# Idle TensorE products of the identity in four waits of the first item of a fused attention, Mamba and expert kernel

## The chip, the cores and the metric

The kernel runs on one core of a Trainium2 chip, as one program. The metric is device time in microseconds (us) for one execution, and the number to forecast is the median of several executions. Engines are named as in the profile: PE is TensorE (PEld its weight loads), DVE is VectorE, ACT is ScalarE, POOL is GpSimd, SP is the engine that issues most transfers.

## The reference

Eight items go through three layers. Everything is f32 at the boundary.

```python
# 1. token mixing, x: (64 features, 256 positions, 4 heads) per item
q, k, v = (proj(x, W, b) for W, b in qkv)            # 64 -> 64 per head
ew, ek = exp(w_bias * local_mask), exp(k)
y = sigmoid(q) * (ew @ (ek * v)) / (ew @ ek)
h = layernorm(y @ out_w + out_b + flatten(x))        # 256 rows of 256
h = concatenate([h, txt])                            # 384 rows of 256
# 2. Mamba on x2 = layernorm(h): widen to 2 x 512, convolve by 4 taps, silu -> u
dbc = u @ W_x; delta = softplus(dbc[:, :16] @ W_dt + b_dt)
state = state * exp(delta * A) + delta * u * B[t]    # 16 states, a scan over 384 steps
y = (sum over states of state * C[t] + u * D) * silu(z)
h = h + layernorm(x2 + y @ W_out)
# 3. two rounds of 8 experts (2 of 4 groups, 1 of 2 in each) on layernorm(h)
z = z + sum over e of combine[:, e] * (silu(zn @ w1[e].T) @ w2[e].T)
```

## The kernel before

Each engine runs one list of stages, written out by hand as text: `START` holds the stages of the first item (and the beginning of the second), `PERIOD` those that repeat for each later item. A `+` or `-` behind a stage moves it an item on or back. `order(engine)` walks that text, and each engine's loop issues what the stage says, in that order; semaphores join the engines. Items overlap: while DVE, ACT and POOL scan one item's states, PE multiplies for the experts of the item before. In the first item no earlier item is there to overlap with, and PE has only that item's own products between waits.

The first item's opening goes as follows, with the stages' names in the tables. PE multiplies `project.0` to `project.3` (q, k, v), then `mix.0` and `mix.1` (the two sums over positions). DVE makes y of them (`tok_y`), PE turns it (`turn_mixed`, L471), ACT copies it out of PSUM (`ytt`), and PE multiplies by `out_w` and adds the residual through identity blocks (`mix_out`, L479 and L482). DVE normalizes twice (`tok_stats`, `tok_norm`, `tok_x2`). PE turns the result (`turn_x2`, L491), ACT copies it (`x2t`), and PE widens it in four blocks (`widen_x.0` to `.3`, tiles X2T and WIN). ACT applies the first tap to each (`tap`, L663), DVE the other three (`conv`, L865), ACT the silu (`u`). PE then makes `dbc` (tiles U and WX), ACT copies it (`dt`), PE multiplies for `delta` (tiles DT and WDT), DVE splits B and C into three bf16 parts (`bc`, L879 to L887). After that come the softplus, `widen_z` (the gate, again X2T and WIN) and the scans (L939).

Between these stages DVE also reads each staged block of the expert weights for its largest value: `w1_max.0` to `w1_max.7` (L1063). The blocks come through three buffers (HH); SP issues `w1_load.n` (L429) when `w1_max` has finished with the block that lay there three loads before. In DVE's list `w1_max.3` stands behind `tok_norm`, `w1_max.4` to `.7` behind `tok_x2`, and `conv.0` behind these.

An f32 product on PE appears as two MATMUL rows, each with its own weight load; a turn of a 128x128 block appears as one. Waits of PE's stages that matter here:

```python
elif stage == "turn_mixed":
    pe.wait_ge(weights_in[0], ALL_LATER[0])
    pe.wait_ge(yt_made, LB * i + LB)
...
elif stage == "turn_x2":
    kb, = k
    pe.wait_ge(x2_made, i + 1)
...
elif stage == "dbc":
    pe.wait_ge(u_made, M * i + M)
```

`weights_in[0]` counts four early transfers, IDENT (the 128x128 identity) among them. `MP` is a PSUM tensor of four banks; its first two take the scans' input from DVE later in the item.

Of the kernel before, what the change touches and what calls it, by code (L numbers as in the profile page):

```python
# [13 lines left out]
P = 128  # L14
# [155 lines left out]
def order(engine):  # L170

    units = [(unit, 0) for unit in START[engine].split()]
    units += [(unit, period) for period in range(FIRST, B + 3) for unit in PERIOD[engine].split()]
    for unit, period in units:
        item = period + unit.count("+") - unit.count("-")
        stage, *index = unit.strip("+-").split(".")
        if 0 <= item < B:
            yield stage, tuple(int(n) for n in index), item


def fusion_kernel(nc, x, txt, w_qkv, w_res, w_bias_t, mask_t, out_w, rows, w_in, chan, w_x, w_dt, w_out,
                  w_route, norm_w, w1, w2, ident, pick, lower, rows_c, out):
    with ExitStack() as ctx:
        def sb(name, shape, dt=F32):
            return ctx.enter_context(nc.sbuf_tensor(name, shape, dt))

        def pb(name, shape):
            return ctx.enter_context(nc.psum_tensor(name, shape, F32))

        def sem(name):  # L190
            return ctx.enter_context(nc.semaphore(name))
# [26 lines left out]
        IDENT = sb("IDENT", [P, P])  # L218
# [67 lines left out]
        MP = pb("MP", [P, 4, 512])  # L286
        DB = MP[:, 0:2, :].rearrange("p b n -> p (b n)")[:, 0:HM * T]

        def y_out(c):
            return YP[:, c // 2 % 2, c % 2 * D:(c % 2 + 1) * D]  # L290

        def mamba_out(tb):
            return MP[:, tb % 2, 0:D]

# [31 lines left out]
        weights_in = [sem(f"weights_in{n}") for n in range(3)]  # L326
# [52 lines left out]
        ALL_LATER = [16 * len(group) for group in LATER]  # L379
# [58 lines left out]
        def _(pe):  # L438
# [3 lines left out]
            pe.wait_ge(tokens_in, ALL_TOKENS)  # L442
            pe.wait_ge(prepared, 1)
            for stage, k, i in order("PE"):
                if stage == "project":
                    r, = k
                    if i and r:
# [26 lines left out]
                elif stage == "mix_out":  # L474
                    pe.wait_ge(ytt_copied, i + 1)
                    for tb in range(LB):
                        own = slice(tb * P, (tb + 1) * P)
                        for kb in range(KB):
                            nc.tensor.matmul(MP[:, 3, tb * D:(tb + 1) * D], YTT[:, kb, own], OW[:, kb, :],  # L479
                                             start=(kb == 0), stop=False)  # L480
# [56 lines left out]
                elif stage == "y_add":  # L537
                    n, = k
# [8 lines left out]
                elif stage == "mamba_out":  # L547
# [7 lines left out]
                    for m in range(M):  # L555
                        nc.tensor.matmul(mamba_out(tb), SZ[:, m, own], WOUT[:, m, :], start=(m == 0), stop=False)  # L556
                    for kb in range(KB):
                        mm = nc.tensor.matmul(mamba_out(tb)[:, kb * P:(kb + 1) * P], X2T[:, i % 2, kb, own], IDENT[:, :],
                                              start=False, stop=(kb == KB - 1))
# [23 lines left out]
                elif stage == "up":  # L583
                    n, half = k
# [13 lines left out]
                elif stage == "down":  # L598
                    n, tb = k
# [175 lines left out]
        def _(dve):  # L775
# [27 lines left out]
            for stage, k, i in order("DVE"):  # L803
# [148 lines left out]
                elif stage == "out_stats":  # L952
                    tb, = k
                    dve.wait_ge(mamba_projected, TB * i + tb + 1)
                    link(v.bn_stats(STAT_B[:, tb, :], mamba_out(tb)))
                    v.bn_aggr(MV_B[:, 0, tb, :], STAT_B[:, tb, :]).then_inc(var3, 1)
                    dve.wait_ge(var3, TB * i + tb + 1)
# [293 lines left out]
```

## Time and profile before

| what | us |
|---|---|
| median of three runs | 1714.91 |
| lowest and highest of them | 1710.92, 1716.37 |
| the profiled execution's own time | 1711.41 |
| its span, first to last instruction | 1709.6 |

The times are those of whole executions. The profile describes one further execution, whose span is 1.8 us shorter than its own time and which lies 3.5 us under the median. Durations below are read from that one execution; its clock has its origin at its first instruction. The granted clock is the share of 2.4 GHz that PE was given: 1.00 or, at 1.2 GHz, 0.50.

### The profile page before, as it was taken

To read this page: it belongs to the slowest core of one execution; us is meant where nothing else is said; L and a number is where in the kernel's file an instruction comes from. 1 tells how busy PE (TensorE), PEld (TensorE's weight loads), DVE (VectorE), ACT (ScalarE), POOL (GpSimd) and SP (SyncE) were. 2 spreads that over 40 slices of the span, in tenths; PEclk is the share of its full clock that TensorE was granted. 3 is DMA by queue.
4 is the path that set the end of the run, shared out by engine and by line. 5 is a ranking of instruction groups with operands and counts; after the bars stand their busy time and mean duration, and the time that the engine had idled before them with its cause. 6 is when DMAs were issued, how large, how long until landed. Compare 5 with 4: busy or idle time off the path is not lost. (4 is left out here: it accounts for less than half of the span.)

```text
span 1709.6 us, 24171 instructions
## 1 busy us (share of the span) xinstructions
PE 1531.2 (90%) x8696; PEld 1078.4 (63%) x8696; DVE 1369.0 (80%) x2117; ACT 1097.9 (64%) x1727; POOL 855.6 (50%) x490
## 2 busy tenths in 40 slices
PE   6476789999989999899989999999989999789989
PEld 4243456666766666666766666666766676567767
DVE  5999779897999779897899779997999779864232
ACT  1783288665976489665986389665976388653342
POOL 0196237562665437562676427562675427662121
PEclk7798899899989999899999999899989999999999
DMA  7231016450463315550463316550463306540000
GB/s 271 85 110 55 16 24 139 102 107 21 93 142 77 70 31 128 115 107 21 91 145 81 66 28 134 113 107 21 93 142 74 67 20 136 117 100 10 1 1 10
DMA packets 46148, 139.62 MB, mean 82 GB/s; under 512 B 5690, under 2 KB 26684, under 8 KB 45900
## 3 DMA queue, kind: packets, MB, share of 16 engines
q0 software_dynamic: 16128, 88.09, 26.1%
q1 hardware_dynamic: 29900, 49.99, 9.4%
q8 instruction: 69, 1.13, 0.3%
q14 instruction: 51, 0.42, 0.1%
HBM read 46.44 MB, written 3.54 MB: 29 GB/s over the span
## 5 line engine op out<-in xcount | busy, mean ns | idle before, releaser
L440 PE MATMUL YP<-W,HH 128*128 128x256 f16 (+1 forms) x3840 | 628.4, 315 | 7.3 <-POOL HH L1168 5.5
L440 PEld LDWEIGHTS YP<-W,HH 128*128 128x128 f16 (+1 forms) x3840 | 509.5, 135 | 98.1 <-POOL HH L1168 12.0
L440 PE MATMUL HP<-ZNT,W 128*128 128x384 f16 x3072 | 552.6, 332 | 11.4 <-ACT HF L738 9.5
L1129 POOL TENSOR_TENSOR ST<-ST,CB 128x1536 f32<-128x1536 f32 x128 | 449.4, 3511 | 94.9 <-DVE ST L939 94.3
L939 DVE TENSOR_TENSOR_SCAN ST<-DA,MP 128x768 f32<-128x768 f32 x256 | 448.1, 1751 | 19.8 <-ACT DA L712 5.1
L1168 POOL TENSOR_TENSOR HH<-HF,HH 128x768 f16<-128x768 f32 x128 | 218.0, 1730 | 461.1 <-DVE HF L1011 461.1
L440 PEld LDWEIGHTS HP<-ZNT,W 128*128 128x128 f16 x3072 | 301.2, 99 | 227.1 <-issue 29.9
L712 ACT ACTIVATE DA<-DEL,CHAN 128x383 f32<-128x383 f32 x512 | 270.7, 602 | 51.3 <-DVE ST L939 50.5
L926 DVE TENSOR_TENSOR MP<-DU,MP 128x768 f32<-128x768 f32 x256 | 245.1, 957 | 15.6 <-PE MP L440 3.6
L738 ACT ACTIVATE HH<-HP,UNSCALE 128x384 f32<-128x384 f32 x256 | 142.6, 578 | 169.5 <-PE HP L440 88.0
L1058 DVE SCALAR_TENSOR_TENSOR Z<-YP,COMB,Z 128x256 f32<-128x256 f32 x384 | 166.9, 475 | 82.1 <-PE YP L440 81.3
L738 ACT ACTIVATE HF<-HP,UNSCALE 128x384 f32<-128x384 f32 x256 | 142.9, 577 | 72.9 <-PE HP L440 71.8
L1138 POOL DMA_DIRECT2D U<-ST x112 | 99.9, 892 | 83.6 <-DMA U<-ST 66.5
L1011 DVE TENSOR_SCALAR HF<-HF,HSCALE 128x768 f32<-128x768 f32 x128 | 96.7, 766 | 53.0 <-ACT HH L747 53.0
L747 ACT ACTIVATE HH<-HF,HSCALE 128x768 f16<-128x768 f32 x128 | 119.8, 936 | 19.2 <-PE YP L440 15.9
L738 ACT ACT_TABLE_LOAD x86 | 110.3, 1283 | 16.7 <-PE YP L440 15.3
L440 PE MATMUL MP<-X2T,WIN 128*128 128x384 f32 x244 | 92.3, 508 | 7.6 <-ACT SZ L697 4.5
L440 PE MATMUL MP<-BC,PICK 128*128 128x384 bf16 x128 | 43.5, 340 | 52.3 <-DVE MP L926 52.3
L712 ACT ACT_TABLE_LOAD x66 | 84.7, 1283 | 1.2
L440 PEld LDWEIGHTS MP<-X2T,WIN 128*128 128x128 f32 x244 | 45.8, 196 | 35.7 <-ACT SZ L697 6.4
L865 DVE SCALAR_TENSOR_TENSOR ST<-MP,CHAN,ST 128x383 f32<-128x383 f32 (+2 forms) x87 | 52.3, 614 | 17.7 <-ACT ST L663 15.6
L440 PEld LDWEIGHTS MP<-BC,PICK 128*128 128x128 bf16 x128 | 13.0, 102 | 79.7 <-DVE MP L926 74.0
(205 smaller groups left out, 1330.2 us busy)
## 6 DMA issues: line engine op xcount, KB each, us to landing
U<-ST POOLq DMA_DIRECT2D x112, 768.0 KB, 6.2
CB<-rows_c SPq DMA_DIRECT2D x128, 192.0 KB, 3.1
HH<-in_w SPq DMA_DIRECT2D x24, 512.0 KB, 4.7
out_h<-Z SPq DMA_DIRECT2D x8, 384.0 KB, 2.5
X<-in_x SPq DMA_DIRECT2D x8, 256.0 KB, 3.5
W<-in_w SPq DMA_DIRECT2D x4, 512.0 KB, 9.3
H<-in_txt SPq DMA_DIRECT2D x8, 128.0 KB, 3.6
WIN<-in_w_in SPq DMA_DIRECT2D x1, 1024.0 KB, 6.8
```

The costliest lines, as they stand in the source:

```text
L440: return nc.tensor.matmul(out_, lhsT, rhs, start=(k == 0), stop=(k == n - 1))
L712: ins = a.activation(DA[:, n % DAS, m, 1:], DEL[:, m, 1:], ACT.Exp, scale=CHAN[:, m, C_A + s:C_A + s + 1])
L738: a.activation(to, HP[:, fb % 2, 0:T], ACT.Silu, scale=UNSCALE[:, 0:1]).then_inc(silued, 1)
L747: a.activation(HS[:, 0, own, :], HF[:, own, :], ACT.Copy, scale=HSCALE[:, 0:1]).then_inc(hi_made, 1)
L865: ins = v.scalar_tensor_tensor(out=CONV[:, m, j:], in0=xin[:, 0:T - j], scalar=CHAN[:, m, TAPS - 1 - j:TAPS - j], in1=CONV[:, m, j:], op0= ...
L926: v.tensor_tensor(DB.rearrange("p (m t) -> p m t", m=HM), DU[:, own, :], MP[:, 2, 0:T].unsqueeze(1).to_broadcast([P, HM, T]), ALU.mult).th ...
L939: v.tensor_tensor_scan(wide(ST[:, s % RING, own, :]), wide(DA[:, n % DAS, own, :]), DB, 0.0, ALU.mult, ALU.add).then_inc(scanned, 1)
L1011: v.tensor_scalar(HF[:, own, :], HF[:, own, :], HSCALE[:, 0:1], None, ALU.mult).then_inc(h_scaled, 1)
L1058: v.scalar_tensor_tensor(out=z[:, tb, :], in0=y_out(c), scalar=COMB[:, n // E, tb, n % E:n % E + 1], in1=z[:, tb, :], op0=ALU.mult, op1=AL ...
L1129: g.tensor_tensor(ST[:, s % RING], ST[:, s % RING], CB[:, n % CBS, :].unsqueeze(1).to_broadcast([P, M, T]), ALU.mult).then_inc(hc_made, 1)
L1138: g.dma_start(Y[:, :, :], ST[:, s % RING], accum_op=ALU.add).then_inc(y_summed, 16)
L1168: g.tensor_tensor(HS[:, 1, own, :], HF[:, own, :], HS[:, 0, own, :], ALU.subtract).then_inc(low_made, 1)
```

## The change

PE alone gets new instructions, in the first item alone. Ahead of four stages, and ahead of the waits in them, it multiplies the identity by itself into the first 128 columns of MP's first bank: 9 times before `turn_mixed`, 20 before `turn_x2.0`, 12 before `dbc`, 4 before `widen_z.0`. Nothing reads the products. The order tables and the other engines' instructions are as before.

```diff
+        IDLE = MP[:, 0, 0:P]
+        BUSY = {("turn_mixed", ()): 9, ("turn_x2", (0,)): 20, ("dbc", ()): 12, ("widen_z", (0,)): 4}
...
             for stage, k, i in order("PE"):
+                if i == 0 and (stage, k) in BUSY:
+                    pe.wait_ge(weights_in[0], ALL_LATER[0])
+                    for n in range(BUSY[stage, k]):
+                        nc.tensor.matmul(IDLE, IDENT[:, :], IDENT[:, :], start=True, stop=True)
```

On PE, from `mix.1` to `turn_x2`, before the change (L440 is a helper that issues most products, EK and EWT the operands of `mix`, SG y, OW and WRES those of `mix_out`; in these rows an f32 product counts once):

```order
L440 MATMUL MP<-EK,EWT 128x512 x2
L471 MATMUL MP<-IDENT,SG 128x128 x4
L479 MATMUL MP<-OW,EK 128x256 x2
L482 MATMUL MP<-WRES,X 128x64 x4
L479 MATMUL MP<-OW,EK 128x256 x2
L482 MATMUL MP<-WRES,X 128x64 x4
L491 MATMUL MP<-IDENT,EK 128x128 x3
```

The same place of PE with the change, where the added lines move the line numbers (L440 is now L444, L471 is L479, L479 is L487, L482 is L490, L491 is L499, and L452 is the idle product):

```order
L444 MATMUL MP<-EK,EWT 128x512 x2
L452 MATMUL MP<-IDENT 128x128 x9
L479 MATMUL MP<-IDENT,SG 128x128 x4
L487 MATMUL MP<-OW,EK 128x256 x2
L490 MATMUL MP<-WRES,X 128x64 x4
L487 MATMUL MP<-OW,EK 128x256 x2
L490 MATMUL MP<-WRES,X 128x64 x4
L452 MATMUL MP<-IDENT 128x128 x20
L499 MATMUL MP<-IDENT,EK 128x128 x3
```

Nine products now stand between `mix.1` and the turn of y, and twenty between `mix_out` and the turn of x2; the rest keeps its order.

On PE, from the last block of `widen_x` to `widen_z.0`, before the change (U and WX are the operands of `dbc`, DT and WDT those of `delta`):

```order
L440 MATMUL YP<-X2T,WIN 128x384 x2
L440 MATMUL MP<-U,WX 128x384 x4
L440 MATMUL MP<-DT,WDT 128x384
L440 MATMUL HP<-DT,WDT 128x384
L440 MATMUL YP<-DT,WDT 128x384 x2
L440 MATMUL MP<-X2T,WIN 128x384 x2
```

And with the change:

```order
L444 MATMUL YP<-X2T,WIN 128x384 x2
L452 MATMUL MP<-IDENT 128x128 x12
L444 MATMUL MP<-U,WX 128x384 x4
L444 MATMUL MP<-DT,WDT 128x384
L444 MATMUL HP<-DT,WDT 128x384
L444 MATMUL YP<-DT,WDT 128x384 x2
L452 MATMUL MP<-IDENT 128x128 x4
L444 MATMUL MP<-X2T,WIN 128x384 x2
```

Twelve products stand between `widen_x.3` and `dbc`, four between `delta` and `widen_z.0`.

## Rows read from the trace of the kernel before

**Rows 1.** The page: span, then busy time, share and instructions of each engine.

```profile
span 1709.6 us, 24171 instructions
...
PE 1531.2 (90%) x8696; PEld 1078.4 (63%) x8696; DVE 1369.0 (80%) x2117; ACT 1097.9 (64%) x1727; POOL 855.6 (50%) x490
```

**Rows 2.** Timeline of PE, first 60 us: start, us, work, idle before and releaser.

```profile
19.95 0.63 PE L471 MATMUL MP<-IDENT,SG 128*128 128x128 f32 x4 [3.55 <-DVE SG L823]
21.27 1.84 PE L479 MATMUL MP<-OW,EK 128*128 128x256 f32 x4 [0.69 <-ACT EK L647]
...
34.82 0.90 PE L491 MATMUL MP<-IDENT,EK 128*128 128x128 f32 x3 [6.70 <-DVE EK L852]
...
36.94 2.93 PE L440 MATMUL MP<-X2T,WIN 128*128 128x384 f32 x4 [0.58 <-ACT X2T L653]
...
43.42 1.45 PE L440 MATMUL YP<-X2T,WIN 128*128 128x384 f32 x4
49.42 4.24 PE L440 MATMUL MP<-U,WX 128*128 128x384 f32 x8 [4.55 <-ACT U L670]
...
58.89 2.77 PE L440 MATMUL MP<-X2T,WIN 128*128 128x384 f32 x4 [1.82 <-DVE DU L893]
```

**Rows 3.** Windows: length, busy PE, PEld, DVE, ACT, POOL; granted clock, DMA, GB/s.

```profile
14.80:21.40 6.60, 2.36 (x9) 0.94 (x8) 6.46 (x8) 0.60 (x1) 0.00 (x0) 1.00 1.03 415
21.60:28.10 6.50, 6.50 (x24) 5.67 (x22) 1.58 (x2) 0.00 (x0) 0.00 (x0) 0.50 0.89 349
34.80:41.90 7.10, 6.50 (x14) 3.98 (x15) 5.03 (x5) 1.65 (x3) 1.82 (x1) 0.50 0.79 249
42.10:48.80 6.70, 2.77 (x9) 1.33 (x7) 6.45 (x12) 4.57 (x7) 0.00 (x0) 1.00 0.32 109
49.00:52.20 3.20, 2.77 (x5) 1.56 (x6) 3.20 (x4) 0.37 (x1) 0.00 (x0) 0.50 0.35 86
52.40:55.60 3.20, 2.63 (x8) 1.23 (x7) 1.58 (x5) 0.90 (x2) 0.38 (x1) 1.00 0.96 352
...
113.80:117.00 3.20, 3.20 (x7) 1.75 (x6) 3.11 (x4) 2.45 (x3) 2.71 (x1) 0.50 0.56 180
```

**Rows 4.** Timeline of DVE, 13 to 55 us.

```profile
13.71 0.18 DVE L859 CAST PICK<-PICKF 128x32 bf16<-128x32 f32 x1 [3.02 <-DMA PICKF<-in_pick]
...
28.22 0.76 DVE L829 BATCH_NORM_STATS2 STAT_T<-MP 128x6 f32<-128x256 f32 x2 [5.04 <-PE MP L482]
...
34.68 2.33 DVE L1063 TENSOR_REDUCE WMAX<-HH 128x2 f32<-128x1024 f32 x2
...
40.30 1.22 DVE L1063 TENSOR_REDUCE WMAX<-HH 128x2 f32<-128x1024 f32 x1 [1.76 <-DMA HH<-in_w]
41.44 1.91 DVE L865 SCALAR_TENSOR_TENSOR ST<-MP,CHAN,ST 128x383 f32<-128x383 f32 x3
...
54.21 0.55 DVE L879 CAST BC<-MP 32x384 bf16<-32x384 f32 x1 [1.52 <-ACT DT L675]
```

**Rows 5.** Timeline of ACT, 34 to 66 us.

```profile
39.91 0.67 ACT L663 ACTIVATE ST<-MP,CHAN 128x384 f32<-128x384 f32 x1 [3.02 <-PE MP L440]
...
61.80 0.49 ACT L697 ACTIVATE SZ<-MP 128x384 f32<-128x384 f32 x1
```

**Rows 6.** Timeline of SP's queue, 20 to 40 us: issues of transfers.

```profile
33.59 2.66 SPq L429 DMA_DIRECT2D HH<-in_w  x2
```

**Rows 7.** Timeline of PE near the end, products of the idle ones' shape (L558).

```profile
1537.11 0.61 PE L558 MATMUL MP<-IDENT,X2T 128*128 128x128 f32 x4
1537.56 1.89 PE L556 MATMUL MP<-WOUT,SZ 128*128 128x256 f32 x8
```

**Rows 8.** Timeline of PE, 105 to 145 us: a wait, and the second item's `mix_out`.

```profile
112.42 0.34 PE L440 MATMUL MP<-BC,PICK 128*128 128x384 bf16 x1 [3.34 <-DVE MP L926]
...
141.11 1.13 PE L479 MATMUL MP<-OW,EK 128*128 128x256 f32 x4 [0.19 <-ACT EK L647]
...
143.83 1.00 PE L482 MATMUL MP<-WRES,X 65*128 65x64 f32 x8
```

## The prediction

> **What bounds the kernel now.** The profiled execution took 1711.41 us, 1.8 more than its span [rows 1]. PE is busy 90% of it, mostly with the experts of later items, but the change touches only the first 60 us, so I read that stretch alone: first PE's timeline for its waits, then the granted clock in windows laid between those waits, then the engine that each wait ends on.
>
> PE waits at the four edited places: 3.55 us before the turn of y at 19.95, 6.70 before the turn of x2 at 34.82, 4.55 before `dbc` at 49.42, 1.82 before `widen_z.0` at 58.89 [rows 2]. The clock shows 1.00 until 21.4 and 0.50 from 21.6; 0.50 up to 41.9 and 1.00 from 42.1; 1.00 up to 48.8 and 0.50 from 49.0; 1.00 again from 52.4 [rows 3]. So `mix_out` (21.27 to 28.12), most of `widen_x` and most of `dbc` ran at 1.2 GHz.
>
> Who waits for these products matters more than their speed. DVE sat 5.04 us until `mix_out` ended and began its statistics at 28.22: there PE ends last [rows 4]. `conv.0` began at 41.44 straight behind `w1_max.7` (40.30 plus 1.22), which had waited 1.76 us for a staged block of weights: there a transfer ends last. `bc` began at 54.21 after DVE had waited 1.52 for the copy of `dbc`: PE again.
>
> **The change, part by part.** It adds 45 products, 90 MATMUL rows, all in waits. Their shape stands in one place of the trace: four rows of L558 take 0.45 us from start to next start at a clock of 1.00 [rows 7], so a product costs 0.225 us, and I double that, 0.45, at 0.50. Nine cost 2.0 us (4.1 at half clock), twenty 4.5 (9.0), twelve 2.7 (5.4), four 0.9 (1.8).
>
> The added wait on IDENT's transfers costs nothing: PICKF, which SP issues behind them, had landed by 13.71 [rows 4], and the first products are due at 19.95 - 3.55 = 16.40.
>
> *First wait.* The clock is 1.00 there [rows 3], so nine products run from 16.4 to 18.4 and leave 1.55 us of the wait open. What can be won is `mix_out` at full clock. The second item's `mix_out`, the same 24 rows, ran from 141.11 to 144.83, 3.72 us [rows 8]; the first item's took 28.12 - 21.27 = 6.85. That bounds the term by 3.1 us. At the other end it is nothing, if the clock falls at 21.5 as before. Between them: the clock fell 5.1 us after PE's last product before the wait (16.40 to 21.5), 4.0 us after it at the third wait (44.87 to 48.9), and by at most 4.7 after it in a later wait of 3.34 (109.08 to 113.8) [rows 2, 3, 8]. Products that end 2.0 us later would by 4.0 to 5.1 us put the fall at 22.4 to 23.5, that is 0.9 to 2.0 us of `mix_out` at full clock. Each such us does 6.85 / 3.72 = 1.84 us of the slow work and saves 0.84: 0.8 to 1.7 us. I take 1.0, toward the lower end, since nothing shows that the fall must move at all. The four turns at 19.95 are the only other work in the gap. The Trainium skill, TensorE: Matmul & The Clock Gate, section Part 4: PE-mode transpose, says that turns do not count as busy for the clock as products do. By that rule the gap runs from 18.4 to 21.27 without a break, the clock falls soon after, and the term stays between nothing and 1.7; the turns at 34.82, behind which the clock stayed at 0.50 to 41.9, agree with the rule without proving it.
>
> *Second wait.* PE enters it at half clock. `dbc` brought the clock up after 2.9 us of unbroken work (49.42 to 52.3), `widen_x` after 5.1 (36.94 to 42.0) [rows 2, 3]. So 6.4 to 11.3 of the twenty products run slowly and the others fast: 2.9 + 3.1 = 6.0 us, or 5.1 + 2.0 = 7.1, against a wait of 6.70. At worst the turn of x2 is 0.4 us late, and the reader, `conv.0`, had 41.44 - 40.58 = 0.86 us to spare behind the first tap [rows 4, 5]. Then `widen_x` runs fast, which is what the twenty are worth, and it is worth nothing: `conv.0` waits for `w1_max.7`, whose block SP issued as the second of two at 33.59 to 36.25 [rows 6], once `w1_max.4` (the first of two from 34.68) was done. Neither that issue nor its 4 us of transfer looks at `widen_x`. I take 0.
>
> *Third wait.* With `widen_x` at full clock (four rows in 1.45 us at 43.42), its 16 rows end some 5.8 us after 36.94, near 42.7, and the twelve products near 45.4. `dbc` still waits for `conv` and stays at 49.42. An open wait of 4.0 us is left, close to the 4.55 in which the clock fell [rows 2]. So `dbc` starts slow again: 0. If it did not, its eight rows would take 2.9 us in place of 4.24, and DVE, which idled 1.52 there, would pass on 1.3: the upper bound.
>
> *Fourth wait.* Four products fit into 1.82 us at either clock. `widen_z.0` now ends at 61.66, and ACT reads it at 61.80 without having idled [rows 2, 5]. Faster wins nothing: 0.
>
> Of `mix_out` alone a saving reaches DVE, and it goes on to everything behind it (the three blocks' maxima that stand ahead in DVE's list were done 5.04 us before 28.22). I let it reach the end whole; no row shows that, so it is an upper bound as well. Sum: 1.0 + 0 + 0 + 0. The profiled execution would go from 1711.4 to 1710.4; the median lies 3.5 above it, so **1713.9**.
>
> **Rivals.** *The clock holds through all of `mix_out`.* 3.1 us, 1711.8. For it: only 1.55 us of the first wait stays open, less than half of the 3.34 to 4.55 us that lost the clock. The Trainium skill, TensorE: Matmul & The Clock Gate, section Why this matters for your kernels, has short gaps keep the clock and long ones lose it, which would make this the outcome. Against it: turns and the 0.69 us wait for ACT's copy follow, and PE's products resume only 2.9 us after the idle ones end.
>
> *It holds there, and before `dbc` too.* 3.1 + 1.3 = 4.4 us, 1710.5. Against it: the 4.0 us left open in the third wait.
>
> *Nothing moves.* The clock falls at 21.5, the faster `widen_x` is not waited for: 1714.9. For it: that execution would do all that the change can do and not save a microsecond.
>
> *The twenty overrun.* If the clock does not rise under them they take 9.0 us against 6.70; less the 0.86 to spare `conv.0` is 1.4 us late: 1716.3. It turns to a loss once more than 13.6 of the twenty run slowly (0.45 n + 0.225 (20 - n) over 7.56). Against it: `dbc` raised the clock in 2.9 us with products of the same height.
>
> **How the numbers follow.** Chances: forecast 0.40, nothing moves 0.22, held through `mix_out` 0.24, held at `dbc` too 0.05, overrun 0.09. About 0.3%, 5.1 us, is what a measurement of this kernel can tell from no change, and no case reaches it by itself: the largest gain is 4.4 and the loss 1.4. The three runs of before span 5.45 us, half of it 2.7. The range takes that below the held case and above the one in which nothing moves: 1709.1 to 1717.6; the two cases outside of these, together 0.14, lie inside it as well. Faster by over 0.3% needs a held case and medians that fall well: 0.08 of the 0.29 there, 0.03 of the rest, together 0.11. Slower: 0.05, mostly the overrun with an unlucky median. Same: 0.84.
>
> **What would show it.** Right: idle products of about 0.11 us a row from 16.4 to 18.4; a clock of 0.50 for at least part of `mix_out`; a clock of 1.00 before 34.8 and a `widen_x` near 5.5 us, with `conv.0` still straight behind `w1_max.7`; `dbc` still slow. Wrong: `mix_out` in 3.7 us with DVE's statistics at 25; idle products that end after 34.82 or after the other waits; `conv.0` behind ACT's tap in place of the weights; or a lead at 28.22 that is gone when the scans start.

## The result, and the profile after

The changed kernel took 1703.05 us (median of seven runs, 1699.55 to 1714.48), against 1713.78 for seven runs of the kernel before: a ratio of 0.9944, with an interval of 0.9924 to 0.9963. It is 0.56% faster, and lies below the forecast range of 1709.1 to 1717.6.

The profiled execution is one of the seven and their slowest, 1714.48. So its rows can say what the added products do in the opening, but not where the 10 us went by which the median fell. The page, with the columns of [rows 1]:

```profile
span 1712.7 us, 24351 instructions
...
PE 1541.9 (90%) x8786; PEld 1089.2 (64%) x8786; DVE 1367.8 (80%) x2117; ACT 1098.7 (64%) x1727; POOL 856.3 (50%) x490
```

PE has 90 MATMUL rows and 90 weight loads more and is busy 10.7 us longer; the busy times of the other engines move by 1.2 us at most. PE's timeline of the opening answers to [rows 2] (L452 is the idle product):

```profile
16.17 2.17 PE L452 MATMUL MP<-IDENT 128*128 128x128 f32 x18
20.62 0.63 PE L479 MATMUL MP<-IDENT,SG 128*128 128x128 f32 x4 [2.29 <-DVE SG L831]
21.94 2.07 PE L487 MATMUL MP<-OW,EK 128*128 128x256 f32 x4 [0.69 <-ACT EK L655]
...
28.82 6.05 PE L452 MATMUL MP<-IDENT 128*128 128x128 f32 x40
35.74 0.55 PE L499 MATMUL MP<-IDENT,EK 128*128 128x128 f32 x3 [0.87 <-DVE EK L860]
...
42.52 2.84 PE L452 MATMUL MP<-IDENT 128*128 128x128 f32 x24
49.95 5.49 PE L444 MATMUL MP<-U,WX 128*128 128x384 f32 x8 [4.59 <-ACT U L678]
```

The clock, in windows as in [rows 3]:

```profile
14.80:21.30 6.50, 4.17 (x26) 2.97 (x24) 6.01 (x8) 0.53 (x3) 0.00 (x0) 1.00 1.02 408
21.50:28.70 7.20, 6.76 (x24) 6.04 (x24) 2.36 (x3) 0.39 (x1) 0.00 (x0) 0.50 0.88 332
28.90:31.50 2.60, 2.60 (x14) 2.60 (x14) 2.30 (x8) 0.00 (x0) 0.92 (x2) 0.50 0.38 104
31.80:35.70 3.90, 3.07 (x28) 2.88 (x26) 3.68 (x12) 0.00 (x0) 1.06 (x2) 1.00 0.10 14
```

And DVE, as in [rows 4]:

```profile
29.13 0.76 DVE L837 BATCH_NORM_STATS2 STAT_T<-MP 128x6 f32<-128x256 f32 x2 [5.27 <-PE MP L490]
...
40.82 1.22 DVE L1071 TENSOR_REDUCE WMAX<-HH 128x2 f32<-128x1024 f32 x1 [1.52 <-DMA HH<-in_w]
41.95 1.91 DVE L873 SCALAR_TENSOR_TENSOR ST<-MP,CHAN,ST 128x383 f32<-128x383 f32 x3
```

The nine products fit and leave 2.29 us open; the clock still falls near 21.4 and `mix_out` runs slowly to 29.0. The twenty bring the clock up near 31.6 and fit. `conv.0` starts straight behind `w1_max.7` as before. The opening of this execution is the forecast's rival "nothing moves", and it took about what that rival says. Its later items do not run as before, though, as the experiments show.

### The profile page after: what moved, and what is told of

Its sections match the earlier page's. It is cut to its first block and busy times, and to the rows that moved or that the text cites. A ratio compares the mean times of both kernels' runs of the same rounds, so it can differ in the third digit from the quotient of the medians.

```text
span 1712.7 us, 24351 instructions
## 1 busy us (share of the span) xinstructions
PE 1541.9 (90%) x8786; PEld 1089.2 (64%) x8786; DVE 1367.8 (80%) x2117; ACT 1098.7 (64%) x1727; POOL 856.3 (50%) x490
## 5 line engine op out<-in xcount | busy, mean ns | idle before, releaser
L444 PE MATMUL YP<-W,HH 128*128 128x256 f16 (+1 forms) x3840 | 628.9, 315 | 9.6 <-POOL HH L1176 6.6
L444 PEld LDWEIGHTS YP<-W,HH 128*128 128x128 f16 (+1 forms) x3840 | 509.6, 135 | 101.1 <-POOL HH L1176 13.7
L444 PE MATMUL HP<-ZNT,W 128*128 128x384 f16 x3072 | 556.3, 333 | 10.9 <-ACT HF L746 9.2
L444 PEld LDWEIGHTS HP<-ZNT,W 128*128 128x128 f16 x3072 | 302.4, 100 | 229.2 <-issue 33.3
L444 PE MATMUL MP<-X2T,WIN 128*128 128x384 f32 x244 | 92.8, 510 | 6.2 <-ACT SZ L705 5.0
L444 PE MATMUL MP<-BC,PICK 128*128 128x384 bf16 x128 | 43.4, 339 | 51.3 <-DVE MP L934 51.3
L444 PEld LDWEIGHTS MP<-X2T,WIN 128*128 128x128 f32 x244 | 46.1, 198 | 33.6 <-ACT SZ L705 6.4
L873 DVE SCALAR_TENSOR_TENSOR ST<-MP,CHAN,ST 128x383 f32<-128x383 f32 (+2 forms) x87 | 52.3, 614 | 18.3 <-ACT ST L671 16.2
L444 PEld LDWEIGHTS MP<-BC,PICK 128*128 128x128 bf16 x128 | 13.0, 101 | 77.4 <-DVE MP L934 71.6
## 6 DMA issues: line engine op xcount, KB each, us to landing
CB<-rows_c SPq DMA_DIRECT2D x128, 192.0 KB, 3.1
```

The costliest lines, as they stand in the source:

```text
L444: return nc.tensor.matmul(out_, lhsT, rhs, start=(k == 0), stop=(k == n - 1))
L873: ins = v.scalar_tensor_tensor(out=CONV[:, m, j:], in0=xin[:, 0:T - j], scalar=CHAN[:, m, TAPS - 1 - j:TAPS - j], in1=CONV[:, m, j:], op0= ...
```

## The experiments

Ratios are to runs of the kernel before on the same chip, with their 95% intervals; "instructions" are the added MATMUL and weight-load rows, four to a product. Items are numbered from 0, the first. Theories are named in the expectations by letter: A, that the gain comes from the opening alone; B, that spells of half clock in later items fall elsewhere; C, that any instruction more in PE's stream is what counts; D, that what counts is that the program is longer; E, formed on the way, that the added instructions move PE's instruction blocks against a transfer that is waited for.

**The parts of the change.** The same kernel again, and its places apart:

```diff
-        BUSY = {("turn_mixed", ()): 9, ("turn_x2", (0,)): 20, ("dbc", ()): 12, ("widen_z", (0,)): 4}
+        BUSY = {("turn_mixed", ()): 9}                        # first
+        BUSY = {("turn_x2", (0,)): 20}                        # second
+        BUSY = {("dbc", ()): 12, ("widen_z", (0,)): 4}        # last
```

> The changed kernel once more, for a trace of one of its quicker executions: the profiled one took 1714.5 us, the median of seven was 1703.1. Theory A, the opening: the whole gain arises before the first scan; a quick execution then starts its first scan (72.5 before) some 8 to 11 us earlier and the items' periods from first scan to first scan are as before (166, then 190.5 to 195.7). Theory B, later clock spells: the first scan moves by 4.4 us at most, and the rest of the gain, 5 to 9 us, lies in the periods of the later items, where the half-clock stretches (7 to 10 us per item before) are shorter. Both expect a median of 1700 to 1706.

> Only the nine products before turn_mixed. Theory A: they are the only ones whose saving reaches DVE, so most of the gain stays: 1702 to 1706. Theory B: the later items follow whatever moves the opening against the clock, so a gain is possible here too, but it need not be that of the whole change; with mix_out held alone 1709 to 1711.

> Only the twenty before turn_x2. By the working of the prediction they speed widen_x, which nothing waits for: 1712 to 1715 under theory A. Theory B gives no fixed number; a change of over 3 us would speak for it, or for a path through widen_x that the prediction missed.

> Only the twelve before dbc and the four before widen_z.0. Without the twenty before turn_x2, widen_x ends near 44.9, the open wait before dbc shrinks from 4.55 to about 2 us and the clock may hold: up to 1.3 us, 1712 to 1714 under theory A. Theory B: as for the others, more than 3 us is possible in either direction.

Measured: again 0.9950 (0.9932 to 0.9968); first 0.9958 (0.9944 to 0.9973); second 0.9941 (0.9921 to 0.9961); last 0.9937 (0.9917 to 0.9956). Each part alone gains about as much as all, so the gains don't add up. The second and the last part, which the forecast priced at nothing, gain most. In the profiled execution of "second" the first scan began at 73.9 us against 72.5 in the kernel before, and the whole was still done in 1701.75. What this part gains it gains behind the opening: theory A falls.

The profiled execution of "again" took 1699.19, and its opening went the other way than the one shown above. PE:

```profile
17.10 2.17 PE L452 MATMUL MP<-IDENT 128*128 128x128 f32 x18
20.11 0.63 PE L479 MATMUL MP<-IDENT,SG 128*128 128x128 f32 x4 [0.84 <-DVE SG L831]
21.42 1.13 PE L487 MATMUL MP<-OW,EK 128*128 128x256 f32 x4 [0.69 <-ACT EK L655]
...
24.15 1.00 PE L490 MATMUL MP<-WRES,X 65*128 65x64 f32 x8
```

Its clock, one window, and then DVE:

```profile
16.50:33.30 16.80, 12.52 (x94) 11.08 (x92) 14.50 (x28) 1.45 (x3) 3.38 (x5) 1.00 0.84 308
```

```profile
25.26 0.76 DVE L837 BATCH_NORM_STATS2 STAT_T<-MP 128x6 f32<-128x256 f32 x2 [1.91 <-PE MP L490]
...
38.31 1.91 DVE L873 SCALAR_TENSOR_TENSOR ST<-MP,CHAN,ST 128x383 f32<-128x383 f32 x3
```

Here the clock holds, `mix_out` takes 3.73 us (21.42 to 25.15), and the lead of 28.22 - 25.26 = 2.96 us at the statistics is still 3.13 at `conv.0` (41.44 - 38.31) and 2.8 at the first scan (72.5 - 69.7). The forecast's "held" rival is real, in some executions, and is worth 3 us against the kernel before. Against the changed kernel's execution of 1714.48, shown above, the lead is 3.87 us at the statistics and 4.6 at the first scan (74.27 - 69.68), of 15 in all:

```profile
74.27 1.75 DVE L947 TENSOR_TENSOR_SCAN ST<-DA,MP 128x768 f32<-128x768 f32 x1
...
69.68 1.75 DVE L947 TENSOR_TENSOR_SCAN ST<-DA,MP 128x768 f32<-128x768 f32 x1
```

Of the six profiled executions with nine or more full products in the first wait, four ran all of `mix_out` at full clock; of the twelve without, none did.

**No work, little work, work elsewhere.** The new code without a product; one product; one in each place; all 45 behind PE's last stage:

```diff
+        BUSY = {}                                             # empty
+        BUSY = {("turn_mixed", ()): 1}                        # one
+        BUSY = {("turn_mixed", ()): 1, ("turn_x2", (0,)): 1, ("dbc", ()): 1, ("widen_z", (0,)): 1}   # ones
...
+            for n in range(45):                               # tail, with BUSY = {}
+                nc.tensor.matmul(IDLE, IDENT[:, :], IDENT[:, :], start=True, stop=True)
```

> The changed source with an empty table, so PE's instructions are those of before: the null test. All theories expect 1712 to 1715 and a ratio whose interval holds 1. Its trace is a second one of before: theory B (what later items lose depends on where the clock stands when they wait) expects periods of 190 to 196 us in another order than in the first trace. If this kernel came out near 1704, the difference would not be the products at all.

> A single product, 0.2 us, before turn_mixed. It can't hold the clock. Theory A and theory B by way of the opening's clock: no change, 1712 to 1715. Theory C, that any instruction more in PE's stream, or the moved code behind it, is what counts: 1702 to 1707, as with each of the four parts.

> One product in each of the four places. No clock is held by 0.2 us of work: A and B expect 1712 to 1715. Theory C expects 1702 to 1707.

> The same 45 products, all behind PE's last stage, where they run while DVE makes the last additions and the output is stored. Nothing ahead moves, only the program is as long as the changed one. Theories A and B: 1712 to 1716. A theory D, that the program's length moves where things lie in memory: 1702 to 1707.

Measured: empty 1.0000 (0.9982 to 1.0017); one 0.9989 (0.9974 to 1.0004); ones 0.9977 (0.9964 to 0.9991); tail 1.0037 (1.0020 to 1.0055). A program that is longer at its end gains nothing: in the profiled execution of "tail" the time from the first scan of item 0 to that of item 7 is 1325.2 us, against 1325.1 in the kernel before, and what follows takes 318.2 in place of 311.9. So theory D falls. Theory C, which expected 1702 to 1707, missed with "one" (1710.72) and "ones" (1709.07). Four products that take 0.9 us of PE's time in all gain 0.23% even so: their work can hardly be it, and theory E was formed on this.

What it rests on is queue q8 of the page, which fetches instructions: 69 packets in the kernel before, 70 after, one for every 256.9 recorded PE instructions on average (17,729, waits included, over 69 in the kernel before; the expectation below says 256.6). An item of the middle has 2182 such instructions, 8.5 blocks, so a block falls at about the same place in every second item. In the kernel before this place is the last transfer that sums a scan's states (U<-ST, L1138; 768 KB, adding in SBUF), for which DVE's gate waits. The DMA view there, for item 4, in which the gate is late, and item 5, in which it isn't (columns: packets, MB, share; the last row ends with the us from issue to landing):

```profile
q0 software_dynamic: 156, 0.79, 48.6%
q8 instruction: 1, 0.02, 0.7%
...
U<-ST POOLq DMA_DIRECT2D x1, 768.0 KB, 7.2
...
q0 software_dynamic: 144, 0.79, 64.1%
...
U<-ST POOLq DMA_DIRECT2D x1, 768.0 KB, 5.8
```

Timelines of POOL and DVE at these two places, and what PE does behind the gate:

```profile
949.36 3.44 POOL L1129 TENSOR_TENSOR ST<-ST,CB 128x1536 f32<-128x1536 f32 x1 [0.94 <-DVE ST L939]
961.10 1.83 DVE L951 TENSOR_TENSOR SZ<-U,SZ 128x768 f32<-128x768 f32 x2 [2.15 <-DMA U<-ST]
962.99 3.19 PE L556 MATMUL MP<-WOUT,SZ 128*128 128x256 f32 x8 [1.90 <-DVE SZ L951]
...
1143.33 3.44 POOL L1129 TENSOR_TENSOR ST<-ST,CB 128x1536 f32<-128x1536 f32 x1 [1.56 <-DVE ST L939]
1152.95 1.83 DVE L951 TENSOR_TENSOR SZ<-U,SZ 128x768 f32<-128x768 f32 x2 [0.63 <-DMA U<-ST]
1154.83 1.99 PE L556 MATMUL MP<-WOUT,SZ 128*128 128x256 f32 x8 [0.38 <-DVE SZ L951]
```

From the end of POOL's last product to the start of the gate (called the delay below) it is 961.10 - 952.80 = 8.3 us with the fetch and 1152.95 - 1146.77 = 6.2 without. Of the 2.1 us between them 1.5 pass in the transfer itself (7.24 against 5.77 from issue to landing); for the rest it is issued later, behind the transfer before it. PE's wait behind it grows from 0.38 to 1.90, and `mamba_out`'s first eight rows then take 3.19 in place of 1.99, at a granted clock of 0.61 in place of 1.00. The Trainium skill, Advanced Engine Details and Errata, section ISA Cache, gives a line of 16 KB and 256 instructions, which agrees with the 256.9. It doesn't say that such a fetch holds up a transfer.

**Moving the blocks without work.** A product of one column has the same four instructions and next to no work. In the places of the change ("tiny"); 32 of them, half a block, before `turn_x2` ("half"); and 64 full products, a whole block, in the four places ("block"). "Best" puts more full products into the waits and ends 64 instructions past a whole block:

```diff
-                        nc.tensor.matmul(IDLE, IDENT[:, :], IDENT[:, :], start=True, stop=True)
+                        nc.tensor.matmul(IDLE[0:1, 0:1], IDENT[:, 0:1], IDENT[:, 0:1], start=True, stop=True)   # tiny
...
+        BUSY = {("turn_x2", (0,)): 32}                        # half, one-column products
+        BUSY = {("turn_mixed", ()): 9, ("turn_x2", (0,)): 26, ("dbc", ()): 25, ("widen_z", (0,)): 4}    # block, full
+        BUSY = {("turn_mixed", ()): 15, ("turn_x2", (0,)): 24, ("dbc", ()): 30, ("widen_z", (0,)): 5}   # best, full,
...
+                    for n in range(6 if stage == "widen_z" else 0):                                     # and six of one column
...
```

> 45 products in the changed kernel's places and numbers, but of one column each (the identity's first column by itself): as many instructions on PE, 180, and next to no work. Theory E, from the traces so far: PE's instructions come in blocks of 16 KB, one about every 256.6 recorded instructions of PE, and an item has 2182 of them, 8.5 blocks; in before a block lands in every second item (2, 4, 6) inside the last accumulating transfer that the gate waits for, 8.1 to 8.4 us instead of 6.1 to 6.3 from POOL's last product to the gate; instructions added in the first item move the blocks out of it. Theory E expects 1702 to 1707. The clock of the opening (theory A) expects 1712 to 1715, since nothing keeps PE busy.

> 32 products of one column before turn_x2: 128 instructions, half a block. Theory E: the blocks of items 1, 3 and 5 now land where those of 2, 4 and 6 did, so the gain is gone: 1710 to 1715, with long waits (8 us) in odd items. If instead any added instructions help, 1702 to 1707.

> 64 full products (9, 26, 25, 4): 256 instructions, one whole block, with more work in the waits than the change has. Theory E: behind the first item the blocks lie as in before and the gain is gone but for what the opening's clock wins: 1709 to 1715, long waits in items 2, 4, 6. Theory A: at least the change's gain, 1700 to 1706.

> 15, 24, 30 and 5 full products and 6 of one column: 320 instructions, a block and 64, the remainder that the run with 12 and 4 products had (1703.2), and all four waits filled at full clock. Theory E with what the prediction allowed the opening (up to 4.4 us): 1699 to 1704. Without a gain in the opening 1702 to 1706.

Measured: tiny 0.9943 (0.9925 to 0.9962); half 0.9976 (0.9961 to 0.9992); block 0.9967 (0.9950 to 0.9984); best 0.9902 (0.9884 to 0.9920), 1699.98 us against 1714.84, faster than both kernels. Products without work in the change's places gain what the change gains. They don't do it by a higher clock: the granted clock of whole executions averages 0.949 for "tiny" and for the kernel before on that chip, against 0.955 for "block" and 0.959 for "best". A half block moves the late gate to the odd items, as theory E says for items of 8.5 blocks: in its profiled execution the delays of items 1 to 6 are 8.15, 6.28, 8.01, 6.05, 7.89, 6.08 us, against 6.26, 8.10, 6.18, 8.31, 6.18, 8.37 in the kernel before. Theory E expected its gain to be gone; 0.24% of it is left. In its profiled execution all of `mamba_out` runs at full clock behind the late gates, while in the kernel before 24 rows took 8.0 us in place of 6.34 in items 4 and 6. A whole block leaves them where they were (6.11, 8.91, 6.09, 8.27, 6.12, 8.34), and still gains 0.33%: that can be the opening, where this execution held the clock through `mix_out`.

**The four corners.** Full and one-column products, by 180 instructions and by a whole block, on one chip, and 80 one-column products, 320 instructions, which stand 64 past a block as "best" does:

```diff
         BUSY = {("turn_mixed", ()): 9, ("turn_x2", (0,)): 20, ("dbc", ()): 12, ("widen_z", (0,)): 4}    # full; tiny
+        BUSY = {("turn_mixed", ()): 9, ("turn_x2", (0,)): 26, ("dbc", ()): 25, ("widen_z", (0,)): 4}    # block_tiny
+        BUSY = {("turn_mixed", ()): 16, ("turn_x2", (0,)): 26, ("dbc", ()): 31, ("widen_z", (0,)): 7}   # best_tiny
```

> The change again, beside its twin without work. Placement alone (theory E) and no gain in the opening: as e4_tiny, 1704 to 1707. If the opening's clock adds its part: 2 to 5 us under e4_tiny.

> 45 one-column products in the change's places again: 1704 to 1707, ratio 0.994 to 0.996, by placement alone. The opening theory expects no change from it.

> 64 one-column products, 256 instructions, a whole block, without work. Theory E: ratio 1.0 within its interval, long waits for the last sum in items 2, 4 and 6 as in before. If 64 instructions of this kind won as much as 64 full ones (0.9967), the opening's clock would not be what that run gained.

> 80 one-column products, 320 instructions, a block and 64, without work. Theory E: placement's part of the fastest version, 0.994 to 0.996, 1704 to 1708; the rest of its 0.9902 is then the opening's clock.

Measured: full 0.9961 (0.9947 to 0.9975); tiny 0.9973 (0.9959 to 0.9986); block_tiny 0.9999 (0.9984 to 1.0014); best_tiny 0.9965 (0.9951 to 0.9978). The last two differ by 16 products of one column and nothing else, and by 1713.0 - 1705.86 = 7.1 us. Their DMA views at the last transfer of item 4, of block_tiny and then of best_tiny:

```profile
q0 software_dynamic: 176, 0.88, 50.4%
q8 instruction: 1, 0.02, 0.7%
...
U<-ST POOLq DMA_DIRECT2D x1, 768.0 KB, 7.2
```

```profile
q0 software_dynamic: 177, 0.89, 56.5%
...
U<-ST POOLq DMA_DIRECT2D x1, 768.0 KB, 5.7
```

The fetch is there in the one and not in the other, where it lies in the transfer before. The delays of items 1 to 6 are 6.09, 8.78, 6.10, 8.32, 6.11, 8.66 in block_tiny and 6.10, 6.75, 6.11, 6.34, 6.51, 7.15 in best_tiny. From one item's first scan to the next one's, items 2 to 6, it takes 196.6, 190.1, 195.2, 190.4, 196.2 us in block_tiny, long where the gate is late, and 191.3, 191.1, 190.6, 192.0, 191.1 in best_tiny. Behind the three late gates of block_tiny the 24 rows of `mamba_out` take 8.02 us; in best_tiny they take 6.34 in every item. The first eight of them in item 4, again of block_tiny and then of best_tiny:

```profile
967.77 2.86 PE L564 MATMUL MP<-WOUT,SZ 128*128 128x256 f32 x8 [1.91 <-DVE SZ L959]
...
958.62 1.99 PE L564 MATMUL MP<-WOUT,SZ 128*128 128x256 f32 x8 [0.62 <-DVE SZ L959]
```

Two expectations were missed: "tiny" on this chip and best_tiny stay above the ratios of 0.994 to 0.996, though within the times expected.

Over the eighteen profiled executions the time from the first scan of item 0 to that of item 7, 1313 to 1329 us, follows the sum of the delays of items 1 to 6, 39.0 to 44.1 (correlation 0.89). The changed kernel's execution of 1714.48 is among those furthest off: its delays are 7.93, 6.64, 7.11, 6.62, 7.07, 6.51, sum 41.9, `mamba_out` is never slow, and it still takes 1325.4.

All runs but "tail" by what the added instructions leave beyond whole blocks:

| beyond a whole block | kernel (instructions) | ratio |
|---|---|---|
| 0 | empty (0), block_tiny (256), block (256) | 1.0000, 0.9999, 0.9967 |
| 4, 16 | one, ones | 0.9989, 0.9977 |
| 36 | first | 0.9958 |
| 64 | last, best_tiny (320), best (320) | 0.9937, 0.9965, 0.9902 |
| 80 | second | 0.9941 |
| 128 | half | 0.9976 |
| 180 | the change, again, full | 0.9944, 0.9950, 0.9961 |
| 180 | tiny, on two chips | 0.9943, 0.9973 |

## Why the prediction was wrong

Its steps for the opening were sound but for the size of the first wait's term; its sum had no term for what 180 more PE instructions do behind it.

- **The failed step** is "the change touches only the first 60 us, so I read that stretch alone", and with it "of `mix_out` alone a saving reaches DVE": the added instructions were costed by PE's time and by nothing else. The largest gain that any case allowed was 4.4 us; 10.7 came. In its place the runs show that the instructions' number alone is worth 6 to 8 us, and that it moves the fetches of PE's blocks against the summing transfers of later items. In the five profiled executions with 180 instructions the delays of items 2, 4 and 6 are 6.3 to 6.7 us in place of 8.1 to 8.4, while those of items 1, 3 and 5 rise from 6.2 or 6.3 to between 6.6 and 8.0, where the fetch now mostly lies in the last transfer or the one before it; in item 6 it comes 5.5 us or more after the issue, and the transfer lands in 5.8 to 6.0. In sum the delays are 1.5 to 3.7 us shorter, and `mamba_out`'s two slow stretches, 1.7 us each, are gone. One-column twins of the change gain 1714.84 - 1707.21 = 7.6 and 1712.79 - 1706.79 = 6.0 us, and a whole block of the same products nothing.
- **First wait.** The products ran at 16.2 to 18.3, as forecast. That the clock falls later, at 22.4 to 23.5, was shown in no execution: in the change's three profiled executions it fell at 21.4 and 21.75, or held through all of `mix_out`. The term of 1.0 was a value between two outcomes, 0 and 3.1, and both came; DVE's statistics at 25.26 in "again" are a sign of being wrong that the forecast had named. A turn at 20.6 did not keep the clock in the first of them. The Trainium skill, TensorE: Matmul & The Clock Gate, section Part 4: PE-mode transpose, says that turns don't count as busy in the way that other work does; the profile after fits this, since the clock fell when PE had had turns alone from 18.3 to 21.4, but "again" held it over turns alone from 19.3 to 21.4, so the rule is not proved here.
- **Second wait.** Products that fit (28.82 to 34.9), a faster `widen_x`, a `conv.0` held by `w1_max.7` (40.82 plus 1.22, then 41.95): all as forecast, and worth nothing in the opening, as forecast. The overrun did not come.
- **Third and fourth wait.** `dbc` started slowly again after 4.59 us: as forecast, though its eight rows took 5.49 us in place of the 4.24 before. In "best", where thirty products fill that wait, its eight rows take 2.85 us:

```profile
39.04 6.86 PE L452 MATMUL MP<-IDENT 128*128 128x128 f32 x60
46.84 2.85 PE L444 MATMUL MP<-U,WX 128*128 128x384 f32 x8 [0.94 <-ACT U L680]
```

- **That a lead reaches the end whole** holds from `mix_out` to the first scan in "again"; how much of it reaches the end is shown by no single run. "Block" leads block_tiny by 0.9999 - 0.9967 = 0.0032, 5.5 us, with its first scan at 69.9 against 74.0: with more products than the change has, their work is worth that much, and 4.1 of it shows at the first scan. For the change itself the products' work is not resolved: full and tiny differ by 0.0012 on one chip, and their intervals overlap.

Open: how one block of 16 KB makes a transfer of 768 KB land 1.5 us later; and what all of the gain consists of. The medians of best_tiny and block_tiny are 7.1 us apart, their profiled executions 13.6; of these the six delays, which add up to 39.0 and 44.1, are 5.1 and `mamba_out`'s slower rows behind the late gates another 5.0, but no run took either away alone. The full products of "best" are worth 0.9965 - 0.9902 = 0.0063, 10.8 us, over their twin best_tiny, more than the 4.4 that the forecast allowed the opening and than the 5.9 by which the first scan comes earlier (68.5 against 74.4). Nor is it settled why executions of one kernel differ by several us, 1699.55 to 1714.48 for the change: theory B was not tested by itself; that the changed kernel's slowest execution has short delays in items 2, 4 and 6 says that the gates do not settle it alone.

## What to carry to other kernels

Before you believe that filler keeps a clock up, run its twin: the same number of instructions without the work, and the same work in a whole number of blocks (here 256 PE instructions). A kernel with a period, here of 8.5 blocks, can have a block's fetch in the same place of every second item; if a wait ends on a transfer there, look for a packet of the instruction queue in that window, and move it by adding a few instructions to a wait. Here 320 instructions that do both made 0.98%; the work alone ("block") made 0.33%, the place alone (best_tiny) 0.35%.

## What the hardware showed that was not expected

One packet of q8 inside the window of a summing transfer went with 7.2 us from issue to landing in place of 5.7 to 5.8, in each of the windows shown. It matters where in the window: over all 2016 summing transfers of the eighteen traces the 1176 without a packet of an instruction queue land in 5.7 to 6.9 us (median 5.8), and the 98 with one of q8 (and none of q14, the other such queue) 2 to 5 us after the issue in 6.8 to 8.9 (median 7.5). Sixteen products of one column, 64 instructions, were worth 0.3 to 0.4% of a kernel of 1.7 ms. And the same program had `mix_out` in 7.1 us in one execution and in 3.7 in another, by whether the clock was kept over a gap between PE's products, with turns alone in it, that was 3.6 us long (18.34 to 21.94) in the first and 2.2 (19.27 to 21.42) in the second.
